# Two groups instead of three made ahead of a convolution's loop, with the table work reordered

### What is the reference?

```python
K = 2.0 * einsum('hn,hnl->hl', Cs, exp(dtA[:, :, None] * arange(L))).real   # Cs from C, exp(dtA), A
y = irfft(rfft(u * mask, n=2*L) * rfft(K, n=2*L))[..., :L] + u * mask * D
y = y * mask
vals, idx = top_k(softmax(y @ gate_w.T), 2)
h = silu(y @ g.T) * (y @ u.T)                     # per expert
out = x + einsum('bei,hei,be->bh', h, d, weights)
```

### What does the change do?

Ahead of the loop ScalarE and TensorE make two groups; the third is made inside the first round, behind the second round's feed. The first batch's table is multiplied before the coefficients instead of after them. The second batch's waves come before the first copy of `into`, the third batch's behind the second round's state copies, and VectorE splits the third batch's angle work around the first round. The mask is made by one instruction instead of eight, a memset of `ys` and its wait are dropped, and TensorE's idle matmuls are seven and wait for the powers instead of the coefficients.

```diff
@@ -224,7 +224,6 @@
         coef_made = sem("coef_made")
         consts_made = sem("consts_made")
         ident2_made = sem("ident2_made")
-        mask_ready = sem("mask_ready")
         paces_spread = sem("paces_spread")
         growth_spread = sem("growth_spread")
         grown = sem("grown")
@@ -491,7 +490,6 @@
             link(nc.gpsimd.memset(not_first_b[:, :, :], 1.0))
             nc.gpsimd.memset(not_first_a[:, :, 0:1], 0.0).then_inc(starts_marked, 1)
             nc.gpsimd.memset(not_first_b[:, :, 0:1], 0.0).then_inc(starts_marked, 1)
-            nc.gpsimd.memset(ys[:, 1:, :], 0.0).then_inc(ys_cleared, 1)
             for g in range(G):
                 powers(g)
                 mixes(g)
@@ -586,6 +584,7 @@
             waves(0)
             for n in range(1, len(BATCHES)):
                 grown_by(n)
+            waves(1)
 
             def into_out(g):
 
@@ -636,11 +635,9 @@
 
             act.wait_ge(par_in, 32)
             act.wait_ge(pads_out, 16)
-            for g in range(LEAD):
+            for g in range(LEAD - 1):
                 into_out(g)
                 kernel_out(g)
-                if g + 1 < len(BATCHES):
-                    waves(g + 1)
                 if g == 0:
                     for p in range(2):
                         fed_out(p)
@@ -652,6 +649,10 @@
                         fed_out(2 * j + 2 + r)
                     for r in range(2):
                         second_out(2 * j + 2 + r)
+                if j == 0:
+                    waves(2)
+                    into_out(LEAD - 1)
+                    kernel_out(LEAD - 1)
                 if j + LEAD < G:
                     into_out(j + LEAD)
                 if j >= 1:
@@ -817,15 +818,6 @@
                 dve.wait_ge(grown, n + 1)
                 vec.tensor_tensor(tab[:, lo:hi, :], tab[:, lo:hi, :], grow[:, lo:hi, :], ALU.mult).then_inc(tab_made, 1)
 
-            def turns(n):
-
-                lo, hi = BATCHES[n]
-                dve.wait_ge(paces_spread, n)
-                link(offsets(lo, hi))
-                link(rounded(lo, hi))
-                link(wrapped(lo, hi))
-                dve.sem_inc(angle_made, 1)
-
             lo, hi = BATCHES[0]
             dim = [P, hi - lo, NS]
             dve.wait_ge(consts_made, 1)
@@ -838,6 +830,7 @@
             dve.wait_ge(square_made, 1)
             links(vec.reciprocal(t(22), t(22)), doubled())
             link(doubled())
+            table(0)
 
             dve.wait_ge(half_sin, 1)
             links(vec.scalar_tensor_tensor(t(14), t(10), 2.0, t(10), ALU.mult, ALU.mult),
@@ -871,7 +864,6 @@
                   vec.tensor_tensor(in_coef[:, :, 1], t(26), t(17), ALU.add),
                   vec.tensor_tensor(in_coef[:, :, 2], t(26), t(17), ALU.add))
             dve.sem_inc(coef_made, 1)
-            table(0)
 
             def state_step(p, n, out, a, rate, b, after):
 
@@ -1020,7 +1012,6 @@
             def early_rows():
 
                 dve.wait_ge(spare_out, 16)
-                dve.wait_ge(ys_cleared, 2)
                 link(vec.reduce_sum(rank[:, :, early_groups], marked[:, :, early_groups, :], AX.X))
                 within_tile(early_groups)
                 rows_of(0, 0, HALF)
@@ -1032,13 +1023,16 @@
 
             dve.wait_ge(len_in, 16)
             dve.wait_ge(consts_made, 1)
-            link(nc.vector.tensor_copy(len_f[:, :], len_i[:, :]))
-            for c in range(C):
-                last = nc.vector.tensor_scalar(mask_t[:, c, :], len_f[:, :], time_col[:, c:c + 1], None,
-                                               ALU.is_gt, ALU.bypass)
-            last.then_inc(mask_ready, 1)
-            turns(1)
-            dve.wait_ge(mask_ready, 1)
+            dve.wait_ge(paces_spread, 1)
+            links(offsets(*BATCHES[1]), vec.tensor_copy(len_f[:, :], len_i[:, :]))
+            links(rounded(*BATCHES[1]),
+                  vec.tensor_tensor(mask_t[:, :, :], len_f[:, :].unsqueeze(1).to_broadcast([P, C, B]),
+                                    time_col[:, :].unsqueeze(2).to_broadcast([P, C, B]), ALU.is_gt))
+            link(wrapped(*BATCHES[1]))
+            dve.sem_inc(angle_made, 1)
+            dve.wait_ge(paces_spread, 2)
+            link(offsets(*BATCHES[2]))
+            table(1)
             for j in range(G + 1):
                 a, b, done, chained = 2 * j, 2 * j + 1, j >= 1, j < G
                 if j == G:
@@ -1078,8 +1072,10 @@
                 if 3 <= j < G:
                     best_at(j - 3, j - 2)
                 if j == 0:
-                    table(1)
-                    turns(2)
+                    link(rounded(*BATCHES[2]))
+                    link(wrapped(*BATCHES[2]))
+                    dve.sem_inc(angle_made, 1)
+                if j == 1:
                     table(2)
                 if j == G - 1:
                     choose(0, GA)
@@ -1321,17 +1317,15 @@
             pe.wait_ge(gate_in, 16)
             pe.wait_ge(consts_made, 1)
 
-            pe.wait_ge(coef_made, 1)
+            pe.wait_ge(v_made, 1)
             pe.wait_ge(fold_made, 1)
-            stay_awake(8, conv_ps[:, 3, 0:P])
-            for g in range(LEAD):
+            stay_awake(7, conv_ps[:, 3, 0:P])
+            for g in range(LEAD - 1):
                 make_into(g, 0)
                 kernel_row(g, 0)
                 if g == 0:
                     feed(0)
                     feed(1)
-            direct(0)
-            direct(1)
             for j in range(G):
                 a, b, intos = 2 * j, 2 * j + 1, min(G, j + LEAD + 1)
                 if j + 1 < G:
@@ -1341,8 +1335,14 @@
                     pe.wait_ge(state_steps[0], 12 * G)
                     pe.wait_ge(chosen_made, 1)
                     count_tokens(later_a, count_a, slice(0, GA))
+                if j == 0:
+                    direct(a)
+                    direct(b)
                 from_state(a)
                 from_state(b)
+                if j == 0:
+                    make_into(LEAD - 1, 0)
+                    kernel_row(LEAD - 1, 0)
                 if j + LEAD < G:
                     make_into(j + LEAD, max(0, j - 1))
                 if j + 1 < G:
```

### What does the profiler show before the change?

One profiled execution on the slowest core, in us unless ns is written; L12 is line 12 of the kernel. 1 busy time (PEld: TensorE's weight loads), 2 busy tenths in 40 slices (PEclk: granted clock), 3 DMA queues, 4 the chain that ended last, 5 costly groups with the idle time before them and its releaser, 6 DMA issues.

```text
span 468.8 us, 8624 instructions
## 1 busy us (share of the span) xinstructions
PE 384.5 (82%) x2564; PEld 301.7 (64%) x2564; DVE 266.7 (57%) x823; ACT 122.8 (26%) x309; POOL 212.9 (45%) x239
## 2 busy tenths in 40 slices
PE   0063489898987897768899999999999999999990
PEld 0041366676675665537688888888888888888860
DVE  7988279999998899887133333333333333333320
ACT  2312222232322231080122222222222222222220
POOL 7784966646455100005751346335446523643222
PEclk9986599999999999879999999999999999999996
DMA  8201028878899743202999999899989777864550
GB/s 291 90 1 45 2 67 250 269 251 276 271 295 299 220 132 100 64 27 59 348 266 284 270 234 284 249 268 277 276 222 243 188 227 176 152 125 84 92 88 7
DMA packets 37512, 86.37 MB, mean 184 GB/s; under 512 B 6425, under 2 KB 23129, under 8 KB 37337
## 3 DMA queue, kind: packets, MB, share of 16 engines
q1 hardware_dynamic: 25240, 52.18, 35.4%
q0 software_dynamic: 12096, 33.58, 31.1%
q10 hardware_dynamic: 128, 0.03, 0.0%
HBM read 64.19 MB, written 40.44 MB: 223 GB/s over the span
## 4 chain that ended last, share of the span: by engine, by line
PE 63%; DVE 24%; issue 4%; POOL 3%; ACT 3%; DMA 1%; POOLq 0%; ACTq 0%; SPq 0%; DVEq 0%
PE conv_ps L1415 26%; PE conv_ps L1434 14%; DVE state_ps L880 9%; PE state_ps L1424 7%; DVE state L880 5%; PE conv_ps L1269 4%; PE state_ps L1256 3%; DVE arena L943 2%; PE side_ps L1318 2%; PE conv_ps L1373 2%; PE side_ps L1243 1%; ACT state L605 1%; POOL arena L442 1%; PE conv_ps L1441 1%; DVE tmp L782 1%
## 5 line engine op out<-in xcount | busy, mean ns | idle before, releaser
L1415 PE MATMUL conv_ps<-arena,ys_t 128*128 x640 | 127.8, 353 | 1.9 <-DVE ys_t L1181 1.9
L1415 PEld LDWEIGHTS conv_ps<-arena,ys_t 128*128 128x128 f32 x640 | 118.1, 190 | 13.5 <-issue 13.5
L525 POOL DMA_INDIRECT out<-arena,from_row x40 | 62.8, 1570 | 119.9 <-DMA out<-arena,from_row 67.1
L1434 PE MATMUL conv_ps<-arena,hid_t 112*128 x160 | 75.6, 594 | 1.0 <-DVE hid_t L1196 1.0
L1189 DVE TENSOR_TENSOR hid<-silu,conv_ps 128x112 f32<-128x112 f32 x40 | 10.8, 271 | 102.1 <-ACT silu L704 102.1
L880 DVE SCALAR_TENSOR_TENSOR state_ps<-state,tab,state_ps 128x64 f32<-128x64 f32 (+1 forms) x192 | 55.4, 338 | 17.5 <-ACT state L605 16.8
L1201 DVE TENSOR_SCALAR arena<-conv_ps,slot_weight 128x512 f32<-128x512 f32 x40 | 30.0, 751 | 42.8 <-PE conv_ps L1434 42.8
L1269 PE MATMUL conv_ps<-arena 128*128 128x256 f32 x128 | 36.9, 414 | 16.3 <-DVE arena L943 14.8
L442 POOL TENSOR_TENSOR arena<-tab 128x256 f32<-128x256 f32 x32 | 21.6, 697 | 49.9 <-PE conv_ps L1279 39.0
L880 DVE SCALAR_TENSOR_TENSOR state<-state,tab,state_ps 128x32 f32<-128x32 f32 x192 | 41.4, 265 | 0.1
L1434 PEld LDWEIGHTS conv_ps<-arena,hid_t 112*128 112x128 f32 x160 | 27.2, 190 | 21.2 <-issue 21.0
(11 more groups left out here) (206 smaller groups left out, 517.9 us busy)
## 6 DMA issues: line engine op xcount, KB each, us to landing
arena<-gu_t SPq DMA_DIRECT2D x16, 896.0 KB, 7.4
arena<-x_time SPq DMA_DIRECT2D x16, 512.0 KB, 6.4
y_rows<-y_blk SPq DMA_DIRECT2D x64, 128.0 KB, 5.5
arena<-d_t SPq DMA_DIRECT2D x16, 448.0 KB, 10.1
arena<-k_rows SPq DMA_DIRECT2D x16, 256.0 KB, 3.8
out<-arena,from_row POOLq DMA_INDIRECT x44, 7.2
out<-ys SPq DMA_DIRECT2D x1, 512.0 KB, 6.7
arena<-y_rows,from_row POOLq DMA_INDIRECT x20, 7.9
```

Source lines behind the costliest of these rows:

```text
L525: nc.gpsimd.indirect_dma_start(out=out, out_offset=bass.IndirectOffsetOnAxis(ap=from_row[:, t:t + 1], axis=0), in_=od[:, t % R, :], in_off ...
L1415: last = nc.tensor.matmul(gu_ps, ys_t[:, t % 2, c, :], flat[:, bass.ds(bufs[t] * WE + c * GU, GU)], start=(c == 0), stop=(c == C - 1))
L1434: last = nc.tensor.matmul(down_ps[:, n, :], hid_t[:, t % 2, :], flat[0:INTER, bass.ds(bufs[t] * WE + C * GU + n * (L // 2), L // 2)], star ...
```

### How fast was the old version?

| | us |
|---|---|
| Median of 3 runs | 473.4 (471.1 to 481.69) |
| Profiled execution, first to last instruction | 468.8 |
| TensorE busy in it | 384.5 |
| VectorE busy | 266.7 |
| GpSimd busy | 212.9 |
| ScalarE busy | 122.8 |

### Did it help?

New time over old: 0.9703, so faster.

The kernel after takes 457.56 us (median of 4 runs, 455.56 to 461.34), the kernel before 475.14 us beside it (median of 4 runs, 471.1 to 481.69). The ratio on record is 0.9703, 95% interval 0.9656 to 0.9751; the quotient of these two medians is 0.963, and against 471.57 us, the median of seven further runs of the kernel before, 457.56 us is 0.970. The profiled execution after spans 453.7 us, 15.1 us less than the 468.8 us of before.

What follows compares the result with a forecast made beforehand. The prediction took the kernel, where the change acts, to be bound by a chain through four engines, not one engine. Its terms, 3.3 + 14.1 - 3.7 = 13.7 us gained, led to 460 us, range 455 to 466.

Steps and rivals of the forecast that it cites:

- First gain: Ahead of the first round: group 0's powers move under the coefficient chain; first round at 33.2 instead of 36.48, 3.3 us.
- Second gain: Between first and second round: with group 2 behind the feed, second starts some 10 us after first, not 24.14; 14.1 us gained.
- the term of 3.38 us: Ahead of the second round: direct matmuls on a slow clock, 3.38 us, with state matmuls behind them, must run before it starts.
- Given back: Within the second round: third batch's waves and table load before group 2, groups 2 and 3 on TensorE; 12 us, 3.7 lost.
- Nothing behind depends on absolute time: Behind the early rounds: nothing there depends on absolute time, so the 13.7 us gain should reach the end.
- The rival: Early rounds: late transfers stall two or three rounds by 4 us each, ending at 472 us; chances same 0.13, slower 0.03.

### Why was the prediction right in its time, and where its steps missed?

The forecast was 460 us in a range of 455 to 466; 457.56 was measured. A round is one pass of the convolution's loop, and its start is its first state step on VectorE: the first three rounds start at 36.48, 60.62 and 68.94 us before, at 34.70, 44.21 and 54.68 after. The sum forecast 13.7 us, and 14.26 us stand at the third round. That it came so close is in part luck: two of its terms were off by 1.5 us or more and cancelled, and a third had the right size for a wrong reason.

The main cause as the runs show it: in the kernel before, the second round waited for group 2 (the third of the 16 channel groups), which ended on GpSimd at 52.5 us; after, it ends at 40.2, and the second round is fed without it. Of the changes that were put back one at a time in the kernel after, the earlier group 2 is the largest, and it comes from one VectorE instruction, the second batch's table (the product of sines and growth from which GpSimd makes groups 2 to 5) ahead of the first round instead of behind it. With that instruction alone put back, the third round begins 6.61 us later. With three groups made ahead of the loop again it begins 3.32 us later, with the first batch's table alone put back 2.60 us later.

These shares depend on the rest of the order: in the kernel before, the second batch's table alone moved ahead brought 4.69 us, and the deferral of group 2 alone (TensorE and ScalarE take it behind the second round's feed) 4.14. The new places of the waves (ScalarE's sines) and of the third batch's angle and table work were not tried alone. The difference between two runs gives an idea of their part: with the second batch's table moved ahead and three groups ahead of the loop, the third round starts at 64.25 us in the old order of all else and at 58.00 in the new. Of these 6.25 us the first batch's table accounts for some 2.6, so some 3.6 us, an estimate, come from the other reorderings. In that old order TensorE waited 5.61 us for ScalarE, which had the third batch's waves ahead of group 2's copy.

- **First gain, forecast 3.3 us from the earlier first table, measured 1.78.** The forecast took all 3.70 us of group 0's powers off the path, less a part for the second batch's waves. Its matmuls began only 2.39 us sooner (28.15 against 30.54), mainly because the powers, now beside the coefficient chain, slow the chain that the mixes wait for. The coefficients end at 26.18 us, against 24.80 before (there one instruction took 1.84 us beside a memset of GpSimd and ended with it). With the table put back behind them they end at 23.31; 0.45 us of that difference are the table itself. VectorE's instructions of 32 elements per partition, 0.19 us each while GpSimd is idle, wait for GpSimd's; the chain of waits after has these steps:

```profile
19.20 0.45 DVE tab L819
...
21.04 0.56 DVE tmp L745
...
21.62 0.56 DVE tmp L745
...
22.39 1.18 DVE tmp L846
```

- The second batch's waves, which were moved ahead of group 0's copy, then became its limit, because they wait for VectorE's angles. In ScalarE's timeline after, the copy follows the waves at once; the matmuls that it copies had ended at 29.3:

```profile
30.81 0.67 ACT L578 ACTIVATE tab<-tab 128x560 f32<-128x560 f32 x1 [7.35 <-DVEq L1032]
31.39 0.57 ACT L595 COPY into<-side_ps 128x516 f32<-128x516 f32 x1
```

- So the copy starts 0.53 us sooner than the 31.92 of before. From the copy to the first round it takes 3.31 us instead of 4.56, as waves and table load no longer stand between: together 1.78 us. Putting the first table back costs 2.95 us at the first round, so without it the other changes would have made that round 1.17 us later than before.
- **Second gain, the second round some 10 us behind the first instead of 24.14: 9.51 measured.** The time was right, the path was not. The forecast let the second round start behind the first round's direct matmuls (3.38 us) and the state matmuls behind them; in the kernel before these did stand ahead of it. The change puts the direct matmuls behind the second round's feed: after, the feed ends at 42.77, and only then do they run. The round's start is set by VectorE, which ends the third batch's angles at 44.07 and starts the round at 44.21. So the term of 3.38 us was not on this path, and that VectorE's own work also takes some 9.5 us is luck.
- The reason given for the wait was one part too few as well. The prediction put group 2's lateness down to the third batch's work beside it, and the gain to its deferral. Of the 12.3 us by which group 2 now ends sooner, 7.6 are its earlier start, which the second batch's table held up before, and 4.7 its shorter run. The deferral alone, in the kernel before, moved the third round by 4.14 us (ratio 0.9898); all the rest without the deferral moved it by 10.94 us (0.9755). The prediction did not speak of the second table's new place. With that table alone put back, the second round begins at 44.60, near the 44.21 of after, but the third only at 61.29, because group 2 is then awaited one round later.
- **Given back, forecast 3.7 us for a second round of 12 us, measured 2.15 (10.47 less 8.32).** Groups 2 and 3 do pass through TensorE in that round, and the third batch's waves do stand ahead of group 2's copy, but neither they nor a table load were on the path. The load had been made at 22.18 and served both batches; before, too, the third batch's waves ran without a load of their own. The waves ended at 47.75, and the copy then waited 0.61 us for TensorE's matmuls. The direct matmuls of that round took 1.93 us at a granted clock of 1.00. The chain of waits after, from the first round's last matmuls to the third round:

```profile
45.71 1.71 PE conv_ps L1275 x16
47.42 0.92 PE side_ps L1230 x16
48.36 0.60 ACT into L595
...
49.42 0.25 ACT k_sb L616
49.98 1.16 PE side_ps L1230 x16
51.14 1.93 PE conv_ps L1265 x8
...
53.38 0.93 PE state_ps L1252 x8
```

- So the first gain was 1.5 us too large, the loss 1.6 us too large, and by luck the two nearly cancelled; the 0.5 us left over is the second round's.
- **Nothing behind depends on absolute time: nearly so.** The span is 15.1 us shorter, 0.8 us more than the third round's lead. Three late rounds, behind the starts at 128.10 before and 113.81 after, vary in both: 8.99, 10.15 and 9.40 us before, 8.93, 8.74 and 9.24 after, against 8.45 for most others. That is 1.6 us less after, of which the stretch from the loop's end to the expert layer gives back 0.7 (34.63 us before, 35.37 after). In each of these rounds, in both kernels, TensorE's feed starts within 0.15 us of the landing of a transfer of inputs (before, one issued at 145.75 landed 9.4 us later, and the feed began at 155.28). So these rounds wait for inputs. The first expert weights are loaded in the same stretch; whether they slow the inputs was not tried.
- **The rival, late Toeplitz reads and inputs that stall two or three early rounds by 4 us each, did not come.** In the first round after, the direct matmuls start as the feed ends (42.77) and wait for no transfer, and in the second they follow group 3's matmuls at once (51.14). The stalls for inputs come only in the three late rounds; over 8.45 us a round they add up to 1.6 us after and 3.2 before.

### What carries over to other kernels?

A wait for a late product can be moved behind the next round's start, but this pays only if the product is made earlier too; else it is met again one round on, as with the deferral of group 2 alone (4.14 us of 14.26). Follow the late product back to the one instruction that lets it begin, and ask of every engine on the way what stands ahead of it in program order: with the second table alone moved ahead in the kernel before, group 2 was ready at 42.7 us, but its copy stood behind other work in ScalarE's order, TensorE waited 5.61 us for it, and 4.69 us were gained. Work moved into another chain's shadow is not free when both engines then run together: count the slowing of both.

### What did the runs show of the hardware?

VectorE and GpSimd slowed each other, in both directions. A VectorE `tensor_tensor` on 128x32 elements, 0.19 us while GpSimd was idle, took 1.18 us of the chain while GpSimd added 128x512 elements (22.20 to 23.52 us), and ended when that did. GpSimd's two products of 128x256 took 1.20 us beside the state steps, which read PSUM (35.39 after), as much as with VectorE idle (57.27 before), and 3.14 us beside VectorE's angles of the third batch (43.01 before). The Trainium skill's page "SBUF — State Buffer", section "Who interferes with whom", says that a VectorE instruction with two SBUF inputs contends with a GpSimd instruction that reads SBUF, over a shared port pair that is locked exclusively. The trace agrees: 1.18 us for an instruction of 0.19, ending with GpSimd's.

ScalarE's table load ran ahead of the wait of the function that needed it where nothing else of ScalarE stood between: after, the load of 1.28 us ran at 22.18, while the sine waited for VectorE until 30.81. Before, the sine stood behind group 0's kernel row, and its load lay on the chain of waits, 1.28 us from 34.19.
